# Placing the tiles that TensorE loads and the tiles that it streams at two offsets modulo 128 bytes

**Trace summary.** How to read it: one execution, slowest core, us unless ns; L and a number is a source line. 1 busy time by engine, 2 the same in 40 slices (tenths; PEclk the granted TensorE clock), 3 DMA queues, 4 the chain that set the end, 5 groups by cost and what they waited for, 6 DMA issues and landing times.

```text
span 168.5 us, 2884 instructions; the slowest of 8 cores (166.0 to 168.5 us)
## 1 busy us (share of the span) xinstructions
PE 161.3 (96%) x1081; PEld 146.2 (87%) x1081; DVE 141.9 (84%) x371; ACT 85.5 (51%) x149; POOL 22.3 (13%) x40
## 2 busy tenths in 40 slices
PE   6999999999999999999999999999999999999970
PEld 6998788899989989999889899998898999987660
DVE  0799999699999999999998989979999894159960
ACT  3388829778993525464925135625061546423200
POOL 1303263160030040011000400000004000020000
PEclk9999999999999999999999999999999999999998
DMA  5899501900000030000020000000020000000052
GB/s 125 269 318 282 182 12 24 257 32 6 0 0 4 3 122 0 0 4 2 0 106 22 0 0 0 4 0 0 9 118 4 0 0 4 0 0 0 0 204 49
DMA packets 3325, 9.10 MB, mean 54 GB/s; under 512 B 496, under 2 KB 752, under 8 KB 3312
## 3 DMA queue, kind: packets, MB, share of 16 engines
q1 hardware_dynamic: 3168, 8.91, 17.0%
q10 hardware_dynamic: 144, 0.00, 0.0%
HBM read 6.82 MB, written 2.10 MB: 53 GB/s over the span
## 4 chain that ended last, share of the span: by engine, by line
PE 87%; DVE 8%; issue 1%; POOL 1%; ACT 0%; POOLq 0%; DVEq 0%
PE bank L249 15%; PE bank L251 15%; PE bank L250 15%; PE bank L1105 13%; PE bank L1264 5%; PE bank L1231 5%; PE bank L1230 5%; PE bank L1265 4%; PE bank L1273 4%; PE bank L1288 2%; PE bank L1123 1%; DVE stats L699 1%; PE bank L1132 1%; PE bank L1134 1%; DVE msg L903 1%
## 5 line engine op out<-in xcount | busy, mean ns | idle before, releaser
L249 PE MATMUL bank<-ht_hi,w_lo 128*128 128x256 f32 x120 | 33.9, 282 | 0.0
L251 PE MATMUL bank<-ht_hi,w_hi 128*128 128x256 f32 x120 | 33.3, 277 | 0.0
L250 PE MATMUL bank<-ht_lo,w_hi 128*128 128x256 f32 x120 | 33.3, 277 | 0.0
L249 PEld LDWEIGHTS bank<-ht_hi,w_lo 128*128 128x128 f32 x120 | 22.6, 189 | 0.1
L250 PEld LDWEIGHTS bank<-ht_lo,w_hi 128*128 128x128 f32 x120 | 22.5, 188 | 0.1
L251 PEld LDWEIGHTS bank<-ht_hi,w_hi 128*128 128x128 f32 x120 | 22.5, 188 | 0.0
L531 ACT ACTIVATE z_hi<-bank 128x512 fp32r<-128x512 f32 x16 | 9.4, 589 | 12.0 <-PE bank L251 12.0
L1231 PE MATMUL bank<-z_half,z_hi 128*128 128x256 f32 x64 | 15.5, 283 | 0.0
L1230 PE MATMUL bank<-z_hi,z_lo 128*128 128x256 f32 x64 | 15.5, 283 | 0.0
L391 POOL TENSOR_TENSOR rstd<-var,minus_half 128x2 f32<-128x2 f32 x7 | 5.8, 822 | 62.2 <-DVE var L1038 61.9
L244 DVE TENSOR_TENSOR z_lo<-bank,z_hi 128x512 fp32r<-128x512 f32 x16 | 11.0, 685 | 3.2 <-ACT z_hi L531 2.9
(11 more groups left out here) (201 smaller groups left out, 416.4 us busy)
## 6 DMA issues: line engine op xcount, KB each, us to landing
xs<-in_x SPq DMA_DIRECT2D x3, 512.0 KB, 6.1
y_gram<-in_w_fold SPq DMA_DIRECT2D x2, 512.0 KB, 7.0
y_gram<-in_w_lang_t SPq DMA_DIRECT2D x2, 512.0 KB, 4.9
out_x<-x SPq DMA_DIRECT2D x2, 512.0 KB, 2.8
out_x<-x SPq DMA_DIRECT2D x3, 256.0 KB, 2.6
xs<-in_x SPq DMA_DIRECT2D x2, 256.0 KB, 4.0
lang_grav<-in_w_fold SPq DMA_DIRECT2D x1, 512.0 KB, 9.0
x<-in_w_fold SPq DMA_DIRECT2D x1, 512.0 KB, 10.1
```

The lines of the kernel that those rows point to most:

```text
L249: nc.tensor.matmul(dst, lhs_lo, rhs_hi, start=(begins and n == 0), stop=False)
L250: nc.tensor.matmul(dst, lhs_hi, rhs_lo, start=False, stop=False)
L251: last = nc.tensor.matmul(dst, lhs_hi, rhs_hi, start=False, stop=(ends and n == len(pairs) - 1))
```

**Starting point.**

- time, median of 3 runs (lowest to highest): 169.67 us (168.88 to 170.11)
- span of the profiled execution (slowest core; 166.0 to 168.5 over the cores): 168.5 us
- TensorE matmuls: 161.3 us busy, 96%, x1081
- TensorE weight loads (beside the matmuls): 146.2 us busy, 87%, x1081
- VectorE: 141.9 us busy, 84%
- ScalarE: 85.5 us busy, 51%
- L1230 and L1231, z with itself, 256 columns: x64 each, mean 283 ns
- L249, L250, L251 on w and ht, 256 columns: x120 each, mean 282, 277 and 277 ns
- L249, L250, L251 and three other lines on adj_t and h1, 258 columns: x84 in all

**Computes.**

```python
h = relu(layernorm(x))                                       # 256 x 512
q, k = wq @ h, wk @ h
att = softmax(leaky_relu(q[None, :] + k[:, None]))           # 512 x 512
x = x + relu(adj @ h @ att.T + bm[:, None])                  # adj is this layer's weight; adj @ h: the features
h = relu(layernorm(x))
z_l, z_g = h @ W_lang.T, h @ W_grav.T
A_l = relu(zn @ zn.T) * not_eye                              # zn: rows of z_l, normalized
A_g = exp(-(sq + sq.T - 2 * z_g @ z_g.T) / (2 * sigma**2)) * not_eye
K = gate * row_stochastic(A_l * adj) + (1 - gate) * row_stochastic(A_g * adj)
x = x + K @ (h @ W_V.T) @ W_O.T
```

**Patch.**

`sb` gets an argument `at`: it puts an unused tile ahead so that the tile begins at that offset modulo 128 bytes, by a running count of sizes that starts at 0 with the first tile. Some tiles get offset 0 (`WEIGHTS`), others 32 (`MOVING`); adj_t's rows grow from 258 to 288 elements, of which 258 are used. All other tiles stay in their order, and move by the gaps. In z's product with itself the first term loads z_hi and streams z_lo where it loaded z_lo and streamed z_hi: the transpose of the same term.

```diff
--- before.py
+++ after.py
@@ -38,7 +38,19 @@
     assert C == 2 * P and D == 4 * P and B % 2 == 0 and B >= 4
 
     with ExitStack() as ctx:
-        def sb(name, shape, dt=F32):
+        UNIT, LINE = 32, 128
+        WEIGHTS, MOVING = 0, 32
+        laid = [0]
+
+        def sb(name, shape, dt=F32, at=None):
+
+            gap = 0 if at is None else (at - laid[0]) % LINE
+            if gap:
+                ctx.enter_context(nc.sbuf_tensor(f"{name}_gap", [P, gap // 4], F32))
+            size = 4
+            for n in shape[1:]:
+                size *= n
+            laid[0] += gap + -(-size // UNIT) * UNIT
             return ctx.enter_context(nc.sbuf_tensor(name, shape, dt))
 
         def sem(name):
@@ -51,8 +63,8 @@
         ones_col = sb("ones_col", [P, 1])[:]
         minus_half = sb("minus_half", [P, 4])
         adj_off = sb("adj_off", [P, CT, C])
-        adj_t_hi = sb("adj_t_hi", [P, CT, C + 2], F32R)
-        adj_t_lo = sb("adj_t_lo", [P, CT, C + 2], F32R)
+        adj_t_hi = sb("adj_t_hi", [P, CT, C + P // 4], F32R, at=MOVING)[:, :, 0:C + 2]
+        adj_t_lo = sb("adj_t_lo", [P, CT, C + P // 4], F32R, at=MOVING)[:, :, 0:C + 2]
         small = sb("small", [P, 3 * CT + 2])
         wqk = small[:, 0:2 * CT].rearrange("p (t s) -> p t s", t=CT)
         bm_col = small[:, 2 * CT:3 * CT]
@@ -60,10 +72,10 @@
         sigma = small[:, 3 * CT + 1:3 * CT + 2]
         mix = sb("mix", [P, 4])
         neg_rate = sb("neg_rate", [P, 1])
-        w_hi = sb("w_hi", [P, 2, DT, D], F32R)
-        w_lo = sb("w_lo", [P, 2, DT, D], F32R)
-        wvo_hi = sb("wvo_hi", [P, DT, D], F32R)
-        wvo_lo = sb("wvo_lo", [P, DT, D], F32R)
+        w_hi = sb("w_hi", [P, 2, DT, D], F32R, at=WEIGHTS)
+        w_lo = sb("w_lo", [P, 2, DT, D], F32R, at=WEIGHTS)
+        wvo_hi = sb("wvo_hi", [P, DT, D], F32R, at=WEIGHTS)
+        wvo_lo = sb("wvo_lo", [P, DT, D], F32R, at=WEIGHTS)
 
         xs = sb("xs", [P, 2, CT, D])
         x2 = sb("x2", [P, 2, CT, D])
@@ -73,10 +85,10 @@
         rstd1 = sb("rstd1", [P, CT])
         shift1 = sb("shift1", [P, CT])
         normed = sb("normed", [P, CT, D])
-        h1_hi = sb("h1_hi", [P, CT, D], F32R)
-        h1_lo = sb("h1_lo", [P, CT, D], F32R)
-        ah_hi = sb("ah_hi", [P, DT, C], F32R)
-        ah_lo = sb("ah_lo", [P, DT, C], F32R)
+        h1_hi = sb("h1_hi", [P, CT, D], F32R, at=WEIGHTS)
+        h1_lo = sb("h1_lo", [P, CT, D], F32R, at=WEIGHTS)
+        ah_hi = sb("ah_hi", [P, DT, C], F32R, at=WEIGHTS)
+        ah_lo = sb("ah_lo", [P, DT, C], F32R, at=WEIGHTS)
         qk = sb("qk", [P, DT, 2])
         q_part = sb("q_part", [P, 1])
         q_max = sb("q_max", [P, 1])
@@ -91,8 +103,8 @@
         wide = wide_cols[:, :].rearrange("p (g n) -> p g n", n=DT)
         att = sb("att", [P, DT, D])
         normed2 = att[:, 0:CT, :]
-        att_hi = sb("att_hi", [P, DT, D], F32R)
-        att_lo = sb("att_lo", [P, DT, D], F32R)
+        att_hi = sb("att_hi", [P, DT, D], F32R, at=MOVING)
+        att_lo = sb("att_lo", [P, DT, D], F32R, at=MOVING)
         att_sum = sb("att_sum", [P, D])
         sum_cols = sb("sum_cols", [P, DT])
         inv_cols = sb("inv_cols", [P, DT])
@@ -103,11 +115,11 @@
         var2 = sb("var2", [P, CT])
         rstd2 = sb("rstd2", [P, CT])
         shift2 = sb("shift2", [P, 1])
-        ht_hi = sb("ht_hi", [P, 2, DT, C], F32R)
-        ht_lo = sb("ht_lo", [P, 2, DT, C], F32R)
-        z_hi = sb("z_hi", [P, 2, DT, C], F32R)
-        z_lo = sb("z_lo", [P, 2, DT, C], F32R)
-        z_half = sb("z_half", [P, 2, DT, C], F32R)
+        ht_hi = sb("ht_hi", [P, 2, DT, C], F32R, at=MOVING)
+        ht_lo = sb("ht_lo", [P, 2, DT, C], F32R, at=MOVING)
+        z_hi = sb("z_hi", [P, 2, DT, C], F32R, at=WEIGHTS)
+        z_lo = sb("z_lo", [P, 2, DT, C], F32R, at=MOVING)
+        z_half = sb("z_half", [P, 2, DT, C], F32R, at=MOVING)
         y_gram = sb("y_gram", [P, 2, 2, CT, C])
         ys, gram = y_gram[:, 0], y_gram[:, 1]
         cols = sb("cols", [P, 4])
@@ -117,10 +129,10 @@
         lang_grav = sb("lang_grav", [P, 2, CT, C])
         lang, grav = lang_grav[:, 0], lang_grav[:, 1]
         own = lang_grav[:, 0].rearrange("p t (s c) -> p (t s) c", s=2)
-        u_hi = sb("u_hi", [P, CT, D], F32R)
-        u_lo = sb("u_lo", [P, CT, D], F32R)
-        kt_hi = sb("kt_hi", [P, CT, C], F32R)
-        kt_lo = sb("kt_lo", [P, CT, C], F32R)
+        u_hi = sb("u_hi", [P, CT, D], F32R, at=MOVING)
+        u_lo = sb("u_lo", [P, CT, D], F32R, at=MOVING)
+        kt_hi = sb("kt_hi", [P, CT, C], F32R, at=WEIGHTS)
+        kt_lo = sb("kt_lo", [P, CT, C], F32R, at=WEIGHTS)
 
         bank = ctx.enter_context(nc.psum_tensor("bank", [P, 8, 512], F32))
 
@@ -1227,7 +1239,7 @@
 
                             pe.wait_ge(z_split[w][e // 2], b_count)
                             pe.wait_ge(z_half_made[w][e // 2], b_count)
-                        nc.tensor.matmul(dst, z_lo[:, w, e, nodes], z_hi[:, w, e, :], start=n == 0, stop=False)
+                        nc.tensor.matmul(dst, z_hi[:, w, e, nodes], z_lo[:, w, e, :], start=n == 0, stop=False)
                         last = nc.tensor.matmul(dst, z_hi[:, w, e, nodes], z_half[:, w, e, :], start=False,
                                                 stop=n == DT - 1)
                     if ct == CT - 1:
```

**Predicted.** It took TensorE to bound the kernel, with 87% of the chain. Of 0.77, 0.4 and 0.5 us, 1.7 us at most, it counted on the self product and a third of the rest, about 1.0 us: 168.7 us, from 167.0 to 170.2.

**Outcome.** About level: a run takes 0.49% more time than it did.

| | before | after |
|---|---|---|
| median of 22 runs each (lowest to highest) | 169.18 us (168.74 to 170.57) | 170.22 us (169.55 to 171.61) |
| profiled execution: median core span of each die | 166.7 and 166.6 us | 167.5 and 167.5 us |
| TensorE matmuls busy, x1081 | 161.3 us | 163.1 us |

The ratio after to before, from runs compared on the same chip, is 1.0049 (95% interval 1.0031 to 1.0067): half a per cent slower. The granted clock of the cores lies between 0.997 and 1.000 in the profile of before and between 0.998 and 1.000 in that of after, so the clock is no cause.

What follows compares the result with a forecast made beforehand.

Steps and rivals of the forecast that it cites:

- TensorE bounds the kernel: Whole kernel: TensorE holds 87% of the chain that ended last; the start-to-start time of matmuls is what the change can alter.
- placement can't be all that sets the rate: Weights at 96 with h at 32: one placement showed both 114 and 118 ns a matmul.
- the self product: z's product with itself: its 128 matmuls, at 120 ns each, would give 0.77 us if they came to 114 ns.
- a third of the rest: Share of the gains outside z's product with itself that was counted on, for about 1.0 us together with that product.
- features: Feature products, weights at 32 and streams at 64 and 96: 84 matmuls would give 0.4 us at 114 ns.
- slow stretches: Weights with h: 35 matmuls at 118 ns in each of four turns would give 0.5 us at 114 ns.
- 1.7 us at most: Gain if every such matmul of the self product, features and slow stretches came to 114 ns, nearly all on the critical chain.
- its rival: Loads at 0, streams at 32 slow the 114 ns matmuls to 120 ns: 1.5 us more, 171.2 us; slower by over 1%: 0.12.

**Why the prediction was wrong.**

It said 168.7 us, 1.0 us less than before; the kernel takes 170.22 us, 0.5% more than before (1.0049, interval 1.0031 to 1.0067), just above the range that ended at 170.2.

Main cause: the change moved w from 64 to 32 bytes away from ht, modulo 128. At 64, about 294 of that product's 384 matmuls on each core lay in stretches (unbroken runs of its matmuls) with 113 ns from start to start; at 32 none does, and all stretches have 116 to 118 ns on the mean. The product takes 45.67 us instead of 44.71, 0.96 us more. With w alone moved in the kernel before, and every other tile at its old offset modulo 128, this product took 0.84 us more, every other product stayed within 0.1 us, and the last matmul started 0.81 us later. (The kernel's time rose by 1.8 us in those four executions; the median core was 1.0 us longer, and what lengthened single cores beyond that isn't known.)

Point by point:

- That TensorE bounds the kernel, and that the time between starts is what could change: held. It holds 87% of the chain after, too, and the waits did not grow.
- That placement can't be all that sets the rate, since one placement showed 114 and 118 ns: held. With w at 0 and ht at 64, the old distance modulo 128 at other offsets, 36 matmuls of a core ran at 113 ns and 348 at 118 ns.
- That the self product would come down to 114 ns and give 0.77 us: right direction, wrong size. It came to 117 ns and gave 0.35 us. The gain is placement: with the swap of operands alone it stayed at 15.33 us and the kernel at 169.18 us against 169.14.
- That a third of the rest, features and slow stretches, would come along: it did not. The features (the product of adj_t with h1) stayed at 120 ns a matmul (+0.06 us) and the slow stretches of w with ht at 117 to 118 ns. There was also less to win: it took 35 slow matmuls in each of four turns, 140, where the trace of before has about 90.
- The step that failed: the sum had only gains, "1.7 us at most", as if every product would keep or better its rate. The product that was already fast had its load moved by 32 bytes, and its 113 ns were the thing to lose. The prediction named this in its rival (the fast matmuls of w with ht slowing under loads at 0 and streams at 32), with 120 ns and 1.5 us; the run had 116 to 118 ns and 0.96 us. It counted some 240 such matmuls, and there were about 294. The loss was priced and then left out of the sum.
- Not in the sum at all: the matmuls of 512 columns. The middle half of them ran at 227 to 232 ns before, and at 231 to 235 ns after the change. The products of ah with att, ht with wvo, wv with wo, and kt with u lost 0.25, 0.24, 0.19 and 0.17 us, 0.84 us together before rounding.

With the 0.35 us that the self product gave, and 0.37 us less of waits and early transposes, the last matmul starts 1.11 us later, and the measured medians differ by 1.04 us.

The Trainium skill, "SBUF — State Buffer", section "Who interferes with whom", says that TensorE has two independent read ports, one for the moving operand and one for LDWEIGHTS, and that PE and ACT never wait on anyone. If independent ports meant that it doesn't matter where w lies against ht, the rate would not have moved. The measurement decides otherwise: with w alone moved from 96 to 32, where ht lies, the product went from 44.71 to 46.60 us with no change in its instructions. Whether the two reads meet in the memory or elsewhere, no trace here shows.

**What to carry to other kernels.**

Where TensorE loads new weights for each matmul, read the time between the starts of matmuls stretch by stretch, not the mean duration: rates of 113 and 118 ns lie behind means of 277 to 285 ns. A rule for placing all loads and all streams changes every product at once, so list the products that already run at the best rate and what the rule does to their distance; a fast product of 384 matmuls has more to lose than a slow one of 128 has to gain. An offset modulo 128 does not ensure such a rate: the same two tiles ran at 113 or 118 ns from stretch to stretch of one kernel, and with the same offsets modulo 128 about 294 of their matmuls were fast in the kernel before and 110 in the changed kernel with w put back. When a tile is put back to its old distance from another, note the distance modulo 256 too: there it was 64 before and 192 in the kernel with w put back.

**What the runs showed of the hardware.**

The time between starts of 256-column matmuls, each with its own load of 128 x 128, took few values, as the mean of a stretch. In w with ht it was 113 or 118 ns with load and stream 64 bytes apart modulo 128, 116 to 118 ns at 32 bytes, and 119 to 120 ns at the same offset, where the product took 1.89 us more and the last matmul started 1.95 us later. The rule is not one of distance alone: matmuls of 512 columns, kt with u, ran at 228 to 231 ns on the mean of a kernel with load and stream at the same offset and at 233 to 234 ns at 32 bytes.

The Trainium skill, "TensorE: Matmul & The Clock Gate", section "Back-to-back issue gap", gives N / 2.4 + 2.5 ns for an isolated matmul at the full clock, and says that in a stream of pairs of load and matmul both set the spacing; the estimate from the formula is 109 ns for 256 columns. The rows here, at a granted clock of 1.00, have 113 ns at best and 120 ns at worst: 4 and 11 ns above that estimate.

What picks between 113 and 118 ns at one distance modulo 128 stays open. The kernels with 64 bytes from stream to load modulo 256 had 288 and 294 matmuls at 113 ns, and those with 192 had 36, 44 and 110; that was not tried by itself.
